# A router of centred weights, five late pairs summed by their deviations, and the adjacency's products placed before the logits

## The diff under test

The router's weights are centred over the features on the chip (router_centred = Wr minus its mean over the 128 rows, from one matmul with ones and one VectorE operation), so a product of it with the sum of x times rstd needs no shift. LAST goes from 3 to 5: pairs 11 to 15 are summed by matmuls on x and rstd alone, without the matmuls on the shift, and their transposes of u move: that of pair 11 ahead of the last pair's sum, those of pairs 12 to 15 behind the router's product. GpSimd takes rstd of pairs 13 and 14 ahead of their shifts. The normalised rows of pair 13 move from ScalarE to VectorE. Four matmuls of padding (stay_warm) leave this stretch. ScalarE takes its copies in another order, and the copy of pair 15's transposes goes behind the choice of the first pair's weights.

In the first stage, the products that sort the picked adjacency go ahead of pair 15's linear products, its log is added to the logits' PSUM bank ahead of the logits, the last value rows of pair 6 (`V_EARLY - 2`) go from ahead of pair 15's gather to behind the logits' transposes, with their copy behind the log, and VectorE takes the last clips and sums in another order.

```diff
...
@@ -112,7 +113,7 @@
         end_low = sb("end_low", [P, E])
-        LAST = 3
+        LAST = 5
         OWN = 12
         SLOTS = 2 + B // G - OWN
         stats = sb("stats", [P, SLOTS * T * 6])
...
@@ -242,6 +243,10 @@
         b2_hbm = nc.dram_tensor("b2_hbm", [B, D], f32, kind="Internal").ap()
         block = ctx.enter_context(nc.Block())
+        def late_bank(n):
+            return 4 + n % 2 if n <= NP - LAST else n - (NP - LAST)
         def slot(n):
@@ -453,12 +458,30 @@
             with pool.Fori(1, W1_CUTS // 2) as j:
                 turn(2 * j, 0)
                 turn(2 * j + 1, 1)
-            for n in range(W1_CUTS, NP):
+            for n in range(W1_CUTS, NP - 3):
                 turn(n, slot(n))
                 if n < W1_CUTS + 2:
                     split_low(n - W1_CUTS, n % 2)
-            for n in range(NP - LAST + 1, NP):
+            def late_shift(n):
+                s = slot(n)
+                mean = cut(mean_var, s, 2 * T).rearrange("p (t k) -> p t k", k=2)[:, :, 0]
+                nc.gpsimd.tensor_tensor(cut(minus_mean, s, T), mean, minus_one[:, :],
+                                        ALU.mult).then_inc(minus_mean_ready, 1)
+                pool.wait_ge(minus_mean_ready, n - (NP - 3) + 1)
+                pool.wait_ge(scale_ready, NP + n + 1)
+                nc.gpsimd.tensor_tensor(cut(shift, s, T), cut(minus_mean, s, T), cut(rstd, s, T),
+                                        ALU.mult).then_inc(shift2_ready, 1)
+            for n in range(NP - 3, NP):
+                pool.wait_ge(means_ready, NP + n + 1)
+                layer_norm_scale(pool, n, slot(n), NP)
+                if n == NP - 2:
+                    late_shift(NP - 3)
+            for n in range(NP - 2, NP):
+                late_shift(n)
+            for n in range(NP - 2, NP):
                 pool.wait_ge(shift2_ready, n + 1)
                 for t in range(T):
                     last = nc.gpsimd.tensor_scalar(cut(u, n, T * D, t * D, D), cut(x_sb, n, T * D, t * D, D),
@@ -599,9 +622,10 @@
                 turn(2 * j + 1, 1)
             turn(NP, 0, NP // 2 - 3)
             turn(NP + 1, 1)
-            turn(NP + 2, 0, NP // 2 - 2)
+            turn(NP + 2, 0)
             act.wait_ge(adj_turned, 1)
             nc.scalar.activation(log_adj[:], banks[7][:, 0:K], ACT.Ln, bias=log_eps[:]).then_inc(log_adj_ready, 1)
+            copy_v(V_EARLY - 2, V_BANK)
             copy_v(V_EARLY - 1, V_BANK)
             act.wait_ge(softmax_steps, SM_SHIFTED)
             nc.scalar.activation(expo[:], shifted[:], ACT.Exp).then_inc(exp_ready, 1)
@@ -665,19 +689,21 @@
             copy_y(NP - 1, 1)
             scaled(NP - 5, 1, 0)
             copy_u(NP - 7, 1)
+            copy_u(NP - 6, 0)
+            def copy_late(n):
+                act.wait_ge(u_turned, n + 1)
+                nc.scalar.copy(cut(uT_sb, n, G * N), banks[late_bank(n)]).then_inc(uT_ready, 1)
             scaled(NP - 4, slot(NP - 4), 0)
-            copy_u(NP - 6, 0)
-            copy_u(NP - 5, 1)
-            copy_u(NP - 4, 0)
-            scaled(NP - 3, slot(NP - 3), 0)
+            copy_late(NP - 5)
             act.wait_ge(routing_steps, RT_MAX)
             nc.scalar.activation(route[:, 3 * X:4 * X], route[:, X:2 * X], ACT.Exp, bias=small[:, 0:1],
                                  accum_out=small[:, 1:2]).then_inc(routing_exps, 1)
             nc.scalar.preload_act_table(ACT.Gelu)
-            for n in range(NP - LAST, NP):
-                act.wait_ge(u_turned, n + 1)
-                nc.scalar.copy(cut(uT_sb, n, G * N), banks[n - (NP - LAST) + 1]).then_inc(uT_ready, 1)
+            for n in range(NP - LAST + 1, NP - 1):
+                copy_late(n)
             act.wait_ge(routing_steps, RT_BELOW)
             nc.scalar.activation(route[:, 9 * X:10 * X], route[:, 8 * X:9 * X], ACT.Tanh,
                                  scale=0.5).then_inc(routing_exps, 1)
@@ -694,6 +720,7 @@
             act.wait_ge(routing_steps, RT_OFFSETS)
             for g in range(G):
                 choose_w1(0, g, load_offsets(ACTIVATION, g, 1))
+            copy_late(NP - 1)
             act.wait_ge(routing_steps, RT_B1)
             def turn(n, s):
@@ -905,13 +932,11 @@
                                         .rearrange("p (k h w) -> p k h w", k=K, w=HW),
                                         AX.X, ALU.add).then_inc(logits_ready, 1)
-            dve.wait_ge(q_ready, NP)
+            head_sums(NP - 2, 0)
             dve.wait_ge(logits_ready, NP - 2)
-            clipped_rows(NP - 1, 1, 0)
-            head_sums(NP - 2, 0)
-            dve.wait_ge(q_ready, NP + 1)
-            clipped_rows(NP - 1, 1, 1)
             for g in range(G):
+                dve.wait_ge(q_ready, NP + g)
+                clipped_rows(NP - 1, 1, g)
                 graph_sums(NP - 1, 1, g)
@@ -931,6 +956,9 @@
             chain(nc.vector.tensor_tensor_scan(seg_sum[:, ::-1], same[0:ROWS, E:0:-1], scan[:, ::-1], 0.0,
                                                ALU.mult, ALU.max), softmax_steps, sm, False)
             assert sm[0] == SM_SUMS
+            dve.wait_ge(router_summed, 1)
+            nc.vector.scalar_tensor_tensor(out=router_centred[:], in0=banks[4][:, 0:X], scalar=-1.0 / D,
+                                           in1=router_sb[:], op0=ALU.mult, op1=ALU.add)
             dve.wait_ge(exp_ready, 2)
             chain(nc.vector.tensor_tensor(seg_sum[:], shifted[:], scan[:], ALU.subtract), softmax_steps, sm, False)
             assert sm[0] == SM_SCALED
@@ -944,10 +972,10 @@
                     softmax_steps, sm, hold)
             copy_weights(0, 2 * G, True)
-            def scaled(n, s):
+            def scaled(n, s, tiles=C):
                 dve.wait_ge(shift2_ready, n + 1)
-                for t in range(C):
+                for t in range(tiles):
                     last = nc.vector.tensor_scalar(cut(u, n, T * D, t * D, D), cut(x_sb, n, T * D, t * D, D),
                                                    cut(rstd, s, T, t, 1), cut(shift, s, T, t, 1),
                                                    ALU.mult, ALU.add)
@@ -1003,6 +1031,7 @@
                 add_gnn(n)
                 x1_statistics(n)
                 x1_means(n)
+            scaled(NP - 3, slot(NP - 3), T)
             dve.wait_ge(usum_ready, 1)
             nc.vector.tensor_copy(usum[:, B - LAST * G:B], banks[7][:, 0:LAST * G]).then_inc(usum_copied, 1)
@@ -1270,7 +1299,7 @@
                 if g == G - 1:
                     last.then_inc(v_ready, 1)
-            def turn(i, r):
+            def turn(i, r, values=True):
                 if live(i - 2):
                     n, s = i - 2, r
                     pe.wait_ge(z_lo_ready, n + 1)
@@ -1297,7 +1326,7 @@
                             last = mm(banks[2 + 2 * s + g][:, k * QW:(k + 1) * QW],
                                       cut(edge_sb, n + 2, G * E, g * E + k * P, P), w_lin)
                     last.then_inc(q_ready, 1)
-                if live(i - 3):
+                if live(i - 3) and values:
                     m, g = (i - 3) // G, (i - 3) % G
                     if g == 0 and m >= 1:
                         pe.wait_ge(v_copied, m)
@@ -1314,7 +1343,7 @@
                     last = mm(banks[5][:, E + 2 * j:E + 2 * j + 2], cut(place, k, E, j * P, P),
                               edges_col_r[:].rearrange("p (q k) -> p k q", k=K)[:, k], k == 0, k == K - 1)
             last.then_inc(sorted_ready, 1)
-            for i in range(4, NP + 1):
+            for i in range(4, NP):
                 turn(i, i % 2)
             def gather_graph(n, g):
@@ -1336,18 +1365,19 @@
                               cut(edge_sb, n + 2, G * E, g * E + k * P, P), w_lin)
                 return last
+            turn(NP, 0, False)
             gather_graph(NP - 1, 0)
             linear_graph(NP - 2, 0)
             linear_graph(NP - 2, 1).then_inc(q_ready, 1)
             gather_graph(NP - 1, 1)
-            for g in range(G):
-                linear_graph(NP - 1, g).then_inc(q_ready, 1)
             pe.wait_ge(adj_picked, 2)
             for j in range(K):
                 for k in range(K):
                     last = mm(banks[7][:, j:j + 1], cut(place, k, E, j * P, P).bitcast(f32), adj_edge[:, k:k + 1],
                               k == 0, k == K - 1)
             last.then_inc(adj_turned, 1)
+            for g in range(G):
+                linear_graph(NP - 1, g).then_inc(q_ready, 1)
             def late_values(at, to):
@@ -1359,16 +1389,21 @@
                         value_rows(m, g, bank)
             pe.wait_ge(ident_set, 2)
+            pe.wait_ge(log_adj_ready, 1)
+            pe.wait_ge(weighed_ready, NP + 1)
+            for k in range(K):
+                mm(banks[5][0:ROWS, k * P:(k + 1) * P], log_adj[:, k:k + 1].to_broadcast([P, ROWS]), ident[:],
+                   k == 0, False)
             pe.wait_ge(logits_ready, NP + 1)
-            pe.wait_ge(log_adj_ready, 1)
             for k in range(K):
```

(52 more changed lines are left out.)

## The computation

```python
z = layernorm(x)                                   # per node, no gamma and beta
q = z @ W_lin.T;  v = z @ W_val.T
e = sum(leaky_relu(q[src] + q[dst], 0.2) * a) + log(adj[src, dst] + 1e-8)
attn = exp(e - segment_max(e, src));  attn = attn / segment_sum(attn, src)
x = x + segment_sum(attn * v[dst], src) @ W_out.T

u = layernorm(x)                                   # per node, no gamma and beta
logits = mean(u, over the 256 nodes) @ Wr + br     # 32 graphs x 8 experts
w = softmax(logits)
w = softmax(w * min(1, capacity / (256 * sum(w, over the graphs))))
top_w, top_i = top_k(w, 2);  top_w = softmax(top_w)
y = sum over the two of top_w * (gelu(u @ W1[top_i] + b1[top_i]) @ W2[top_i] + b2[top_i])
out = x + layernorm(y + u) * gamma + beta
```

## Where the time went without the edit

| what | value |
|---|---|
| time, median of 3 runs | 252.42 us (252.32 to 260.79) |
| the profiled execution: its own time | 252.89 us |
| the profiled execution: span | 250.8 us |
| granted TensorE clock, mean of the span | 0.994 |
| TensorE busy (matmuls) | 236.2 us, 94% |
| TensorE weight loads | 221.9 us, 88% |
| VectorE busy | 196.7 us, 78% |
| ScalarE busy | 189.6 us, 76% |
| GpSimd busy | 151.4 us, 60% |
| chain that ended last | TensorE 84%, VectorE 8%, GpSimd 3% of the span |

### One profiled run, no edit

One profiled execution on the slowest core, in us unless ns is written; L12 is line 12 of the kernel. 1 busy time (PEld: TensorE's weight loads), 2 busy tenths in 40 slices (PEclk: granted clock), 3 DMA queues, 4 the chain that ended last, 5 costly groups with the idle time before them and its releaser, 6 DMA issues.

```text
span 250.8 us, 6291 instructions
## 1 busy us (share of the span) xinstructions
PE 236.2 (94%) x1739; PEld 221.9 (88%) x1740; DVE 196.7 (78%) x754; ACT 189.6 (76%) x455; POOL 151.4 (60%) x256
## 2 busy tenths in 40 slices
PE   6789999999899999999898999999999999999990
PEld 5668889899899999999895899999999999999980
DVE  2989999999562899999916154888888888888896
ACT  4579999998266247766877879988888888889450
POOL 5546555556000189778890054887777777777953
PEclk9999999999999999999999999999999999999997
DMA  4997000000000000000000034111111111111112
GB/s 143 332 345 316 1 0 3 0 0 1 3 0 4 0 0 3 0 1 4 0 0 0 3 117 181 44 42 42 42 42 42 42 42 42 42 42 44 42 43 84
DMA packets 10338, 13.37 MB, mean 53 GB/s; under 512 B 936, under 2 KB 9808, under 8 KB 9936
## 3 DMA queue, kind: packets, MB, share of 16 engines
q1 hardware_dynamic: 10320, 13.15, 15.4%
HBM read 8.93 MB, written 4.21 MB: 52 GB/s over the span
## 4 chain that ended last, share of the span: by engine, by line
PE 84%; DVE 8%; POOL 3%; issue 1%; DMA 1%; ACT 1%; POOLq 0%; SPq 0%; DVEq 0%; ACTq 0%
PE psum L1236 82%; PE psum L1395 2%; POOL rstd L283 2%; DMA edges_col_i<-in_edges_col 1%; DVE stats L307 1%; ACT hT L710 1%; DVE mean_var L313 0%; DVE u L814 0%; DVE stats L1122 0%; DVE psum L1110 0%; ACT b_bc L546 0%; DVE psum L1134 0%; DVE part_sum L1110 0%; POOL shift L301 0%; DVE u L896 0%
## 5 line engine op out<-in xcount | busy, mean ns | idle before, releaser
L1236 PE MATMUL psum<-w_sb,hT 128*128 x512 | 62.5, 275 | 0.4 <-ACT hT L710 0.3
L710 ACT ACTIVATE hT<-psum,b_sel 128x256 f32<-128x256 f32 x128 | 50.3, 479 | 15.1 <-PE psum L1236 14.1
L1236 PEld LDWEIGHTS psum<-w_sb,hT 128*128 128x128 f32 x512 | 59.9, 192 | 0.9 <-issue 0.8
L1236 PE MATMUL psum<-z_hi,w_sel 128*128 128x256 f32 x256 | 53.1, 291 | 0.0
L283 POOL TENSOR_TENSOR rstd<-var_eps,minus_half 128x4 f32<-128x4 f32 x46 | 48.2, 1048 | 3.6
L1236 PEld LDWEIGHTS psum<-z_hi,w_sel 128*128 128x128 f32 x256 | 41.6, 189 | 0.2
L689 ACT CAST w_sel<-w_parts 128x512 fp32r x64 | 36.8, 640 | 0.8 <-DVE route L1066 0.8
L298 POOL TENSOR_TENSOR minus_mean<-mean_var,minus_one 128x4 f32<-128x4 f32 x32 | 6.4, 201 | 49.7 <-DVE mean_var L313 48.9
L1236 PE MATMUL psum<-z_lo,w_sel 128*128 128x256 f32 x128 | 36.0, 281 | 0.0
L1236 PE MATMUL psum<-spread,b_bc 128*128 128x256 f32 x128 | 30.4, 380 | 0.2 <-issue 0.2
L437 POOL TENSOR_TENSOR z_lo<-edge_sb,z_hi 128x512 fp32r<-128x512 f32 x16 | 20.6, 1289 | 15.8 <-ACT z_hi L645 15.8
(11 more groups left out here) (180 smaller groups left out, 479.1 us busy)
## 6 DMA issues: line engine op xcount, KB each, us to landing
x_sb<-in_x SPq DMA_DIRECT2D x7, 512.0 KB, 8.7
out_y<-x_sb SPq DMA_DIRECT2D x14, 256.0 KB, 2.1
b_bc<-b_hbm SPq DMA_DIRECT2D x1, 1792.0 KB, 6.3
hT<-in_w SPq DMA_DIRECT2D x1, 1024.0 KB, 7.1
w_sb<-in_w SPq DMA_DIRECT2D x1, 1024.0 KB, 9.2
x_sb<-in_x SPq DMA_DIRECT2D x2, 256.0 KB, 4.1
out_y<-x_sb SPq DMA_DIRECT2D x4, 128.0 KB, 1.7
adj_sb<-in_adj SPq DMA_DIRECT2D x1, 256.0 KB, 5.1
```

Source lines behind the costliest of these rows:

```text
L710: last = nc.scalar.activation(cut(hT, ((s * G + g) * TOP + k) * FC + c, N), banks[2 * g + k][:, c * N:(c + 1) * N], ACT.Gelu, bias=b1_sel[ ...
L1236: return nc.tensor.matmul(out_, lhsT, rhs, start=start, stop=stop)
```

## Measured

Change in run time: +0.62%.

The changed kernel took 254.42 us (median of 15 runs, 252.78 to 257.41) against 252.42 us before; the ratio is 1.0062, with a 95% interval of 1.0034 to 1.0089. So it is 0.6% slower, where a gain of 1.6 us had been forecast. The profiled execution took 254.19 us with a span of 252.4 us, 1.6 us over the span of before.

What follows compares the result with a forecast made beforehand. TensorE was taken to bound the kernel almost everywhere, with two handovers, into the router and the softmax, deciding the changed stretch. 252.4 - 2.5 (router) + 0.9 (softmax) = 250.8 us, between 249.5 and 252.2.

Steps and rivals of the forecast that it cites:

- The softmax's loss of 0.9 us: First stage: pair 7's values wait for pair 6's copy in the same bank; with the router's own product, costs 0.9 us.
- What the log's products saved in front of the values: Before the values start at 68.45: log-adjacency's products leave the path behind the logits, saving near 0.45 us.
- The router's gain of 2.85 us: Last pair's sums into the router: pair 15's sum needs only its rstd, so the sums' copy comes 2.85 us earlier.
- The 0.35 us given back in the routing: Routing: pair 15's transposes come near 132.1, about when TensorE should spread the chosen experts; 0.35 us taken off the gain.
- the strongest way to end slower: Routing and first hidden layers: without padding TensorE idles, the clock falls, about 5 us of matmuls take twice as long: 255.8 us.
- passed on in full to the experts' loop: Behind the routing: the 2.5 us left of the router's gain reaches the experts' loop undiminished.

## Review

### Why the prediction was wrong

The main cause of the measured loss is TensorE's granted clock. In the changed kernel it was at 0.50 from about 128.2 to 135.0 us, through the last sum and much of the routing, and that took back 2.5 us, which is all that the new order gains there with the clock up (2.4 us). The number that shows it: with the late sums' products widened from 1 to 96 columns, in the same order and count, the clock held at 1.00 in that stretch, the first hidden product came at 136.51 us in place of 139.00, and the kernel took 251.78 us, 0.9958 of the kernel before (0.9929 to 0.9987), where the changed kernel took 1.0062 of it. The changed kernel's own executions agree: the four with a mean clock of 0.989 or 0.990 had spans of 251.0 to 251.5 us, the three with 0.973 had 253.7 to 254.0 us.

Point by point, by starts in the profiled executions (a minus is a gain against the kernel before):

| stretch | forecast | changed | changed, sums wide |
|---|---|---|---|
| to the first gather of y | +0.9 | +0.97 | +0.99 |
| from there to the router's product | -2.85 | -1.32 | -2.60 |
| from there to the first hidden product | +0.35 | +1.42 | +0.19 |
| from there to the end of the span | 0 | +0.53 | +0.52 |
| sum | -1.6 | +1.6 | -0.9 |

- **The softmax's loss of 0.9 us: right.** It was said that pair 6's value rows would make pair 7's wait for a copy, and that TensorE and not the softmax ended last there. The loss was 0.97 us, and putting the value rows alone back brought the first gather from 76.29 to 75.36 us. What the log's products saved in front of the values was lost in this wait. Without it the first stage gained nothing either: the kernel before has its first gather at 75.32 us.
- **The router's gain of 2.85 us: right in mechanism, near in size, but only where the clock holds.** It was said that pair 15's sum would wait for its rstd alone, without shift and padding ahead of it. That gave 2.60 us with the sums wide, 2.70 us with them narrow and pair 6's values put back, where the clock stayed up to the router's product, and 1.32 us in the changed kernel. The 0.25 us missing with the sums wide are TensorE's: rstd was there at 128.67 us, but pair 11's transposes, which the change had put ahead of this sum, held it to 128.92. Most of the gain is the padding: with four matmuls of it put back 0.97 us were left.
- **The 0.35 us given back in the routing: near in size where the clock holds (0.19 us), but by luck.** It was put down to pair 15's transposes, which would end about when TensorE is due to spread the chosen experts. With the sums wide they ended at 133.75 us, and the spreading product started at 133.73, only 0.06 us behind VectorE's operand for it, as before (0.05). What grew is one VectorE product of the routing, from 0.15 to 0.32 us. It ran while GpSimd normalised the last rows and ended with it, at 132.98 against 132.97 us: With wide sums and pair 6's values put back it again ended with GpSimd, at 132.13 us, after 0.35 us; in the kernel before GpSimd was done long before it. That GpSimd holds it up fits both traces and was not tested by itself. In the changed kernel the stretch lost 1.42 us: the transposes, the one padding matmul and the small products behind the router's product ran at 0.50.
- **The step that failed: the sum held nothing for the clock.** Padding and the products with the shift were counted as time that TensorE was held, and so as pure gain when taken away. The fall was named only as the strongest way to end slower, priced at 5 us (255.8 us), and for a wrong reason, that TensorE would idle ahead of the last sum. It did not idle: 32 records of one column each filled 124.92 to 128.77 us. The two profiles give the price by the difference of the changed kernel and the one with wide sums: 1.28 us ahead of the router's product and 1.23 us behind it.
- **The last 0.5 us were not foreseen.** The router's gain was taken as passed on in full to the experts' loop. From the first hidden product to the end of the span every kernel that holds the change and whose clock held there took 113.4 to 113.6 us, and the kernel before 112.9. The experts' loop goes from 3.21 to 3.23 us a graph, and the weight loads of its z_hi products from 189 to 192 ns. The kernel before without its padding, run in the same series as kernels with the change, kept 3.21 us and 189 ns, so the loss goes with the change and not with the chip. Why was not tried and stays open.

The Trainium skill, "TensorE: Matmul & The Clock Gate", Part 1, says that TensorE's clock is at half rate by default and that activity releases it. The trace agrees on the two levels, 1.00 and 0.50. The Trainium skill, "TensorE: Matmul & The Clock Gate", Terms, says that a throttled stretch costs about its length times the part of the clock that is missing; by that, 6.8 us at 0.50 would cost an estimated 3.4 us. The measured 2.5 us is less. Part of that stretch is waits for VectorE, ScalarE and GpSimd, whose steps took as long as before there (the copy of the sums 0.17 us in both kernels, GpSimd's rows of u 3.47 and 3.48 us). The Trainium skill, "TensorE: Matmul & The Clock Gate", Part 1, says that the point at which the clock changes varies from run to run; what the executions show fits that, with mean clocks from 0.966 to 0.990 for the changed kernel and from 0.957 to 0.996 for the one before.

What held the clock before was thin as well. The kernel before lost it in 11 of 20 and in 6 of 11 executions of the two later series, and 4 of its 15 executions in the first series took 253.47 us or more. Taking only its four padding matmuls away brought the fall in ten of ten executions. Putting four back into the changed kernel did not restore it (the clock held in one of four executions, and in one of ten with pair 6's values put back too), while with the sums widened it held in four of six, against none of 17. So the padding was what the change took away, and the row of narrow sums is what it put in its place; widening them is the one edit after which the changed kernel kept its clock in most executions. It is not the whole: with pair 6's values put back and the sums narrow, the one execution kept 1.00 through the sums and fell at 129.6 us, behind the router's product, and with wide sums and pair 6's values put back the clock held in only two of six. What decides it in a given execution stays open.

### What to carry to other kernels

Before you take padding matmuls or wider products out of a sparse stretch, price the clock: add the time of the products behind it once more, which is what half the clock costs them, and count over several executions, since one profile with the clock at 1.00 says little about the next. Busy time gave no warning here: TensorE was recorded as fully busy up to the fall. Where the weight loads set the pace, as in these sums (about 0.12 us a record with one column or with 96), a wider moving operand is cheap to try: it cost 0.08 us over 32 records. Padding was dearer: four matmuls of it took 1.6 us of the router's gain of 2.6 us. And a group of products that is moved behind a step must also find its PSUM bank free there: the copy that frees it moves too.

### What the runs showed of the hardware

- TensorE's clock fell with no gap in TensorE's records: in the changed kernel 34 records from 124.8 to 128.0 us, fully busy, and 0.50 from about 128.2 us. One column or 96 took nearly the same time with the clock up (3.63 and 3.71 us for 32 records).
- How long the clock stays down differs from execution to execution of one kernel: the kernel before took from 252.24 to 260.17 us in the later series, with mean clocks from 0.996 down to 0.957, and those with 0.993 or more lie within 252.24 and 252.97 us.
- Without any padding in the sums, the kernel before had the clock at 0.50 from the window at 126 to the one at 144 us, though its hidden products, busy without a gap, had begun at 140.11 us: they did not bring it back at once.
- A VectorE product on 32x8 values took 0.32 and 0.35 us in the two profiles in which it ran beside GpSimd's normalising of the last rows, ending with it both times, and 0.15 us in the kernel before.
